# Where a linear-attention step takes its statistics, and what stands in front of its output product

**Profile.** One profiled execution on the slowest core, in us unless ns is written; L12 is line 12 of the kernel. 1 busy time (PEld: TensorE's weight loads), 2 busy tenths in 40 slices (PEclk: granted clock), 3 DMA queues, 4 the chain that ended last, 5 costly groups with the idle time before them and its releaser, 6 DMA issues.

```text
span 1195.4 us, 16345 instructions
## 1 busy us (share of the span) xinstructions
PE 989.5 (83%) x5748; PEld 781.0 (65%) x5748; DVE 743.7 (62%) x2051; ACT 431.7 (36%) x821; POOL 249.7 (21%) x222
## 2 busy tenths in 40 slices
PE   6888998778888887878898899999887863599992
PEld 5777887656676764444454456777675753599992
DVE  2567776466877766675666634565645664488870
ACT  2323223244323124554544532111144331366661
POOL 6000001010010001122212112000000136478874
PEclk8999999899999997787876779789988975799996
DMA  9150001000000423252232010000000031477754
GB/s 240 34 212 32 1 1 36 1 19 1 10 2 1 124 65 88 59 152 50 77 100 59 18 36 1 1 1 1 1 18 1 32 120 45 138 182 202 190 109 103
DMA packets 54585, 76.50 MB, mean 64 GB/s; under 512 B 8522, under 2 KB 34508, under 8 KB 54224
## 3 DMA queue, kind: packets, MB, share of 16 engines
q1 hardware_dynamic: 46320, 65.92, 18.1%
q0 software_dynamic: 8192, 9.65, 5.1%
HBM read 51.53 MB, written 27.74 MB: 66 GB/s over the span
## 4 chain that ended last, share of the span: by engine, by line
PE 68%; DVE 15%; issue 6%; ACT 4%; DMA 3%; SPq 2%; POOL 2%; POOLq 0%; DVEq 0%; ACTq 0%
PE ring L942 35%; PE s_bank L942 16%; PE pt_bank L942 6%; PE o_bank L942 5%; PE ring L969 2%; DVE s_bank L2016 2%; DVE stats L1786 2%; DVE xT_hl L1889 2%; PE pt_bank L1410 1%; DVE xn L1806 1%; DVE xn L1813 1%; ACT xT_hl L1472 1%; DMA group<-least_hl 1%; POOL slots_x L904 1%; POOL summed L923 1%
## 5 line engine op out<-in xcount | busy, mean ns | idle before, releaser
L942 PE MATMUL ring<-wide_hl,hid_hl 128*128 128x256 f32 x1344 | 172.4, 287 | 8.8 <-DVE xT_hl L1889 4.9
L2016 DVE CUSTOM_DVE_ANT_0 s_bank<-s_bank,causal 128x512 f32<-128x512 f32 (+3 forms) x256 | 120.8, 511 | 87.8 <-PE s_bank L942 87.8
L942 PEld LDWEIGHTS ring<-wide_hl,hid_hl 128*128 128x128 f32 x1344 | 165.9, 193 | 14.0 <-DVE xT_hl L1889 6.7
L942 PE MATMUL s_bank<-group 48*128 48x128 f32 (+7 forms) x384 | 98.6, 444 | 30.8 <-DVE least L2016 13.4
L880 POOL TENSOR_SCALAR_AFFINE_SELECT weights<-weights 128x512 f32<-128x512 f32 x64 | 40.2, 640 | 324.4 <-ACT weights L1544 324.4
L942 PEld LDWEIGHTS s_bank<-group 48*128 48x128 f32 (+1 forms) x384 | 53.2, 222 | 76.6 <-DVE least L2016 45.3
L942 PE MATMUL ring<-xT_hl,wide_hl 128*128 128x512 f32 x384 | 94.7, 402 | 5.1 <-DVE xT_hl L1889 3.2
L942 PEld LDWEIGHTS ring<-xT_hl,wide_hl 128*128 128x128 f32 x384 | 72.2, 191 | 23.4 <-DVE xT_hl L1889 3.7
L1544 ACT ACTIVATE weights<-s_bank 128x512 f32<-128x512 f32 (+1 forms) x96 | 50.2, 523 | 95.2 <-PE s_bank L942 93.4
L923 POOL DMA_INDIRECT summed<-probT,target x48 | 77.2, 1607 | 32.7 <-DVE share L2416 12.5
L1889 DVE TENSOR_TENSOR xT_hl<-ring,xT_hl 128x512 fp32r<-128x512 f32 x62 | 41.4, 688 | 50.9 <-ACT xT_hl L1472 50.4
(11 more groups left out here) (248 smaller groups left out, 1926.7 us busy)
## 6 DMA issues: line engine op xcount, KB each, us to landing
qk<-in_w_rows SPq DMA_DIRECT2D x32, 512.0 KB, 4.8
stacks<-stacked SPq DMA_DIRECT2D x32, 256.0 KB
group<-stacks SPq DMA_DIRECT2D x64, 128.0 KB, 2.9
slots_x<-kvm SPq DMA_DIRECT2D x20, 256.0 KB, 4.3
probT<-slots_x SPq DMA_DIRECT2D x16, 260.0 KB
group<-stacks SPq DMA_DIRECT2D x64, 64.0 KB, 2.9
fold_raw<-in_fold_w SPq DMA_DIRECT2D x2, 1024.0 KB, 6.7
vodd<-in_L_tok_wup SPq DMA_DIRECT2D x4, 512.0 KB, 7.9
```

The costliest lines, as they stand in the source:

```text
L942: return pe.matmul(out, lhsT, rhs, start=start, stop=stop, **kw)
L2016: ins = dve.tensor_tensor_reduce(out=cells, in0=cells, in1=causal[:, T - w:T], scale=1.0, scalar=3.0e38, op0=ALU.add, op1=ALU.min, accum_o ...
```

**Old kernel.**

| what | us |
|---|---|
| time, median of 3 (lowest, highest) | 1191.54 (1190.25, 1205.9) |
| the profiled execution: its time, its span | 1197.17, 1195.4 |
| TensorE busy in that span | 989.5 (83%) |
| VectorE busy | 743.7 (62%) |
| ScalarE busy | 431.7 (36%) |
| GpSimd busy | 249.7 (21%) |

**Computes.**

```python
h = h + _L0_ffn_ref(_layernorm(h, axis=-1), ...)    # "top1"
h = h + _L1_attn_ref(_layernorm(h, axis=-1), ...)   # "linear"
h = h + _L1_ffn_ref(_layernorm(h, axis=-1), ...)    # "route", then the experts
# top1: every expert's product, the chosen one is weighted
y = jnp.take_along_axis(y_all, top1[:, :, None, None], axis=2)[:, :, 0, :]
out = y * weights[:, :, None]
# linear
q = jax.nn.relu(proj(Wq)) / scale; k = jax.nn.relu(proj(Wk)) / scale
v = proj(Wv); u = jax.nn.silu(proj(Wu))
kv = jnp.einsum('bhlk,bhlv->bhkv', k, v)
out = jnp.einsum('bhlk,bhkv->bhlv', q, kv)
out = _srms_norm(out) * u
return jnp.einsum('bld,ed->ble', out, Wo)
# route
probs = jax.nn.sigmoid(xf @ gate_w.T)
top_vals, sel = jax.lax.top_k(probs, 2)
weights = top_vals / (top_vals.sum(-1, keepdims=True) + 1e-06)
ranks = cumsum(onehot(sel)) - 1; slot = sel * capacity + ranks
```

**Change tried.** Four things move; no operation is added or removed. (1) The norms of steps 24 and 25 (linear 0 and 1) are taken between the expert pairs of steps 22 and 23 (after pairs 8 and 12), as those of steps 22 and 23 already are, and no longer after the last pair. (2) In step 24 the norm of step 27 (linear 2) is laid into the step's own chain: statistics ahead of the wait for the root `lin_sd`, scaling behind the normalised output, the root right behind the step's own root on ScalarE; before, all of it followed the residual. (3) In the linear steps with a route beside them (25, 27, 29), ScalarE makes the two `turned` copies first, and the root of two linear steps on and the route's exponential after them. (4) The weights of the route's choice, which need that exponential, are cut out of `route_choice` and computed after the residual.

```diff
 def in_body(u):
-    return stage_of(u - 2) == "heads" or u == 4 * B + 1 or stage_of(u - 2) == stage_of(u) == "top1"
+    return stage_of(u - 2) == "heads" or u == 4 * B + 1 or stage_of(u - 2) == "top1"
...
 # ScalarE, linear
                     act.activation(srms[:, 1, :, :], srms[:, 0, :, :], ACT.Sqrt, scale=1.0 / HD).then_inc(lin_sd, 1)
                     if not beside:
+                        root(u + 3, 0)
+                    if not beside:
                         for key in prep_keys(u + 1)[4:]:
                             take(u + 1, key)
                     elif linear_next(u):
...
-                        choice_exp(u + 1)
-                        if linear_next(u + 2):
-                            root(u + 4, 0)
-                    else:
-                        choice_exp(u + 1)
                     oT_read(act, u)
                     for c in range(KD):
                         turned(u, oT[:, c, :], (u, f"T{2 + c}"))
-                    if u == 6 * B:
-                        root(u + 3, 0)
+                    if beside and linear_next(u + 2):
+                        root(u + 4, 0)
+                    if beside:
+                        choice_exp(u + 1)
                     if beside and not linear_next(u):
                         root(u + 2, 0)
                         prep(u + 2)
...
 # VectorE, top1
-                    if i in (YS // 2, 3 * YS // 4) and stage_of(u + 2) == "top1":
+                    if i in (YS // 2, 3 * YS // 4):
                         norm_part(u + 2, 4 * i // YS - 2)
...
 # VectorE, linear
                 step(dve.tensor_tensor(out=gated, in0=o, in1=gate_u[:, p, :, :], op=ALU.mult))
+                if not beside:
+                    norm_part(u + 3, 0)
                 dve.wait_ge(lin_sd, b + 1)
...
                 if not beside:
+                    norm_part(u + 3, 1)
                     residual(u, "h")
-                    front(u + 3)
                     return
...
                 residual(u, "h")
+                choice_weights(u + 1)
                 ranks_out(u + 1)
...
 # VectorE, out of route_choice
-                dve.wait_ge(gexp, B + b + 1)
+            def choice_weights(u):
+
+                dve.wait_ge(gexp, B + batch_of(u) + 1)
                 step(dve.tensor_scalar(small[:, 4:6, :], small[:, 2:4, :], 1.0, None, ALU.add))
...
                     route_choice(u)
+                    choice_weights(u)
                     ranks_out(u)
```

**Outcome.** New time over old: 0.9881, so faster.

| | before | after |
|---|---|---|
| time, median of 20 runs each, us | 1196.87 | 1184.65 |
| lowest to highest, us | 1190.22 to 1205.9 | 1174.14 to 1192.42 |
| profiled execution: span, us | 1195.4 | 1184.2 |
| TensorE busy in that span, us | 989.5 | 986.5 |
| VectorE busy, us | 743.7 | 744.4 |

The ratio is 0.9881, with a 95% interval of 0.9855 to 0.9907: 14.2 us faster (0.0119 of 1196.87), between 11.1 and 17.4. It is taken from the fast runs alone, and so is not the quotient of the two medians, which lie 12.2 us apart. The engines do the same work as before, but for one table load of 1.28 us more on ScalarE (42 in place of 41): in linear 1 the root now comes ahead of the exponential, so the root's table is loaded once more behind it, and nothing waits for that load. What went is waiting, and time in which TensorE ran at its lower clock.

What follows compares the result with a forecast made beforehand. No engine is full where the change acts; a chain of handovers between TensorE, ScalarE and VectorE bounds it. Gaps of 0.4 + 2.1 + 4.7 + 1.2 + 1.2 = 9.6 us off 1191.5 give 1182 us, between 1177 and 1188.

Steps and rivals of the forecast that it cites:

- Norms between the expert pairs: Between expert pairs VectorE is the bound; only TensorE's wait for ScalarE's root, 0.43 us, goes, counted as 0.4 us.
- way to a slower end: VectorE's pauses of about 3.7 us in two expert steps stall TensorE 7.4 us; other gains shrink to 3.2: 1195.7 us.
- The norm of linear 2 in linear 0's chain: Linear 0: TensorE's 3.09 us wait for linear 1's kvm falls to 0.52; less about half a microsecond, 2.1 us gained.
- The copies: Output products of linear 1 and 2: waits of 5.42 and 1.88 us for turned copies shrink, giving 4.7 and 1.2 us.
- Linear 3: Copies give 2.5 us, but six choice-weight steps come ahead of the last norm and scatter, so only 1.2 us stays.
- The sum: Whole change: 0.4 + 2.1 + 4.7 + 1.2 + 1.2 = 9.6 us, carried on to scatter and experts unchanged.
- The level: Whole kernel's time: 1191.5 less 9.6 gives 1182 us, between 1177 and 1188.

**Why the prediction was right, and where its size fell short.**

**The main cause.** The change is faster because TensorE no longer waits for the turned copies, the two short copies in which ScalarE hands the normalised output of a linear step (linear 0 to 3, one for each batch) to TensorE's output product. ScalarE used to run the choice's exponential, in linear 1 a root as well, ahead of them; with these went table loads of 1.28 us each and waits for VectorE, for the choice in linear 3 and for the statistics in linear 1. TensorE's idle time ahead of the output products of linear 1, 2 and 3 fell from 5.42, 1.88 and 3.17 us to 0.79, 0.79 and 0.73. With this alone (copies in front, the weights of the route's choice behind the residual, norms as before) the kernel took 0.9885 of the time before, interval 0.9848 to 0.9922; the whole change takes 0.9881. By idle time the largest share is linear 1's: between the last expert step and the scatter, TensorE's idle time fell by 4.94 us with linear 1 changed alone, by 2.02 with linear 2 and 3 alone, by 5.78 with all three.

**Norms between the expert pairs, forecast 0.4 us: right in the traces.** VectorE does the same work and loses one wait of 0.43 us for the root. The way from the first pair to the next step's product went from 20.86 to 20.32 us, in the whole change and with this part alone. The prediction's way to a slower end, that VectorE's pauses between the pairs give banks back late and TensorE stalls, didn't come. The timed runs of this part alone (1.0014, 0.9983 to 1.0045) are too coarse for it.

**The norm of linear 2 in linear 0's chain, forecast 2.1 us net: right in the traces.** 2.58 us came off the way to the next step's product with kvm, and 0.50 us were paid on the way before, where TensorE waits 0.46 us for ScalarE's value copies behind the early root. This part alone was timed at 0.9979 (0.9947 to 1.0011), which fits but shows no gain by itself.

**The copies, forecast 4.7 us in linear 1 and 1.2 in linear 2: right as idle time** (4.63 and 1.09, the falls of the waits). The choice weights, six short VectorE steps that need the exponential, have to go behind the residual for the full gain: with them back in the choice, VectorE stood 7.42 us for the exponential in linear 1, and the kernel took 0.9949 of before instead of 0.9881.

**Linear 3, forecast 1.2 us: too large.** The copies gave 2.44 us of idle time there, and the six steps of the weights, now ahead of the last norm, took 1.2 us back, close to the forecast 1.3. But the four scalings of that norm took 2.69 us instead of 1.38, because they ran beside a copy on GpSimd. The prediction took an operation's length from the trace of before and moved it in time without asking what the neighbouring engine would be doing then. From linear 3's output product to the scatter the way became 1.58 us longer (1.17 for the weights and 1.31 for the scaling, less 0.90 for a shorter output product), and only 0.45 us (2.03 less 1.58) stayed of linear 3. It is the earlier output product, and not the weights, that moves the norm into the copy. In all nine traces GpSimd's eight scatters of the route before and its copy end 11.0 to 11.1 us behind the first of these scatters. In the five kernels where the scaling took 1.38 us it began 11.1 to 11.6 us behind that scatter; in the four where it took 2.66 to 2.79 us it began 8.4 to 9.4 us behind it, and two of these have the weights back in the choice or behind the norm.

**The sum, forecast 9.6 us: the traced stretch gave 10.5, the two spans 11.2, the timed runs 14.2 (11.1 to 17.4).** That 9.6 comes so near to 10.5 is partly luck, as two errors cancel. As idle time the sum was too large: 0.54 us came off the expert step and 7.43 us of TensorE's idle time off the rest, 8.0 in all, and most of what is missing is linear 3's. The term that the prediction left out is TensorE's clock. It priced each gap by its length alone, but from linear 0's product with kvm to the scatter the same products took 2.55 us less after the change (99.96 us before, 97.41 after), at a granted clock of 0.88 instead of 0.84. Most of that lies in linear 1: from its product with kvm to linear 2's, TensorE was busy for 29.41 us before and 27.32 after, and that way became 6.35 us shorter where 4.7 were forecast. In the four kernels that keep the wait of 5.4 us in linear 1, the product behind it took 5.09, 5.53, 5.56 and 6.66 us; in the five without that wait it took 3.69 each time, so at this product the wait cost 1.4 to 3.0 us more than its length. Granted clock in the wait: 0.63, 0.71, 0.72 and 0.61, and 1.00 in the short one. The Trainium skill says the same in "TensorE: Matmul & The Clock Gate", Part 1 under "What's actually happening": the array's clock is gated by how busy it has lately been. This trace agrees. From linear 0's product with kvm on TensorE is busy for 99.96 to 103.95 us in those four kernels, and for 97.41 to 99.02 us in the three that remove the wait and have the weights in place. With one trace of each kernel this shows the direction; the size, 2.6 us here and 3.3 between the two means, is known roughly.

**The level, forecast 1182 us, measured 1184.65: helped by luck as well.** The sum was taken off 1191.5 us, the median of the first three executions. Over 20 executions the kernel before took 1196.87 us, and the same sum taken off that gives 1187.3. The base was 5.3 us too low and the gain too small by 2.6 us in the medians (12.2 instead of 9.6), and these two errors point opposite ways.

**What stays open.** The timed runs don't share the gain out as the traces do. Linear 1 alone took 0.9970 (0.9936 to 1.0003), linear 2 and 3 alone 1.0009 (0.9984 to 1.0035), all three 0.9885, better than both together. With all three the traced stretch is only 6.84 us shorter, while the timed gain is 9.3 to 18.2 us; and the norms, which shorten it by another 3.68 us, add nothing that the timed runs show (0.9885 and 0.9881). No trace shows what makes the difference. The single terms are also smaller than what varies ahead of them: the first pair of the last expert step began between 835.26 and 848.91 us in the nine traces, though up to there the kernels differ by one norm at most. So the copies as a whole, with the weights behind the residual, are shown to carry the gain; how much of it linear 1 holds is shown for idle time and clock in the traces, not for the timed runs.

**What to carry to other kernels.**

When an engine serves two consumers, put what the bottleneck engine needs first and what nobody needs soon last, and move with it whatever would make a third engine wait: here the change without its move of the weights gave less than half of the gain (0.9949 of the time before, against 0.9881). Price a gap of TensorE by its length and by the clock of the work behind it. When a step is moved, look up what the neighbouring engines do at the new time: here GpSimd's copy cost the moved scaling 1.3 us. And when the parts of a sum are checked, compare each with its own measurement, as a sum can come out near the result while its parts are off in opposite ways.

**What the runs showed of the hardware.**

Four scalings of 128x256 floats on VectorE took 1.38 us in the five kernels in which GpSimd was idle meanwhile (in one of them they began 0.10 us after GpSimd's copy had ended), and 2.69, 2.73, 2.66 and 2.79 us in the four in which GpSimd ended a scatter's issue and copied a 128x1024 block beside them. In each of these four, one scaling alone is long, 1.68 to 1.82 us instead of 0.41, and it ends 0.16 us after the copy has ended; in the whole change it is the first of the four, 1.72 us. In one kernel an elementwise product of eight numbers per partition took 1.42 us instead of 0.17 beside such a copy. The Trainium skill explains such pairs in "SBUF — State Buffer", "Who interferes with whom": VectorE shares one of its port pairs with GpSimd, and where an instruction of each needs it, one holds it to its end while the other stands still. The four ends just behind the copy agree with a wait of that kind; that it is this port was not tested by itself.

The granted clock fell within a single wait of 5.3 us and was still low when the next product began. Shorter waits were not followed by the same clock each time: behind the 1.88 us ahead of linear 2's output product, that product took 5.28 and 5.26 us in two kernels and 3.69 in two others. When the waits went, some slower stretches turned up elsewhere: in after, the first projections of linear 2, made in linear 1, took 4.45 us, which had taken 3.04. The clock's gain is therefore read from the whole stretch, not from one product.
